# Expert 3x3 convolutions by pairs of rows: four combinations of rows in place of three taps a row

## The chip, the cores and the metric

The kernel runs on one core of one Trainium2 chip. The metric is the time of one execution on the device, in microseconds (us). The engines are PE (matrix products), ACT (activations), DVE (vector work), POOL (general vector work beside it) and SP (here a queue of DMA issues). Each works through its own instructions in order and waits on semaphores for the others. PE writes to eight banks of PSUM (512 f32 per partition each), which ACT and DVE read.

## The reference

Four images of 64 channels, 56 x 56, pass through four layers.

```python
x = L0(x)   # 3x3 convolution with sign weights, in 36 groups of 16 inputs;
            # each group's sum is divided by 16, clipped to -16..15 and rounded; the sum of groups is wrapped to 8 bits
x = L1(x)   # attention over all 3136 pixels, q and k of 8 channels; gamma * out + x
x = L2(x)   # depthwise 3x3, bn, relu, cut; pointwise 64x64, bn, relu, cut
x = L3(x)   # experts:
#   logits = mean(x) @ router_w.T + router_b;  the two best of 8 experts, gates from the softmax
#   shared = silu(bn(conv1x1(x, shared_w)))
#   per chosen expert: h = silu(bn(conv3x3(x, w1[e], pad 1)))      64 -> 128 channels
#                      y = bn(conv1x1(h, w2[e]))                  128 -> 64
#   out = shared + sum(gate * y) + x
```

## The kernel before

An image is held as 128 partitions: 64 channels of the upper 28 rows and 64 of the lower 28. The stages of the program follow one another: a first round (image 0's L0, and the preparation of all weights), and then for each image b an attention and a round. A round b does L2 and the router of image b, L0 and the q, k, v products of image b + 1, and the experts of image e = b - 1. So the experts of image 0 run in round 1, of image 1 in round 2, of image 2 in round 3 (which has no L0), and of image 3 in a tail behind everything.

The order within a round is written out by hand. A round is 72 blocks (`BLOCKS`), and each engine's `image_round` goes through the blocks in order and issues what belongs to each: L0's steps (`MAINS`, `SUMS`, spread over `SPAN` = 58 blocks), the taps of the depthwise convolution and the steps of the router (`PLANS`), the q, k, v products (`QK_AT`, `V_AT`), and one block of an expert's convolution (`conv`).

L0 is 72 steps. PE makes a step in a pair of banks (`main_step`, L848), ACT rounds it to int16 (`round_step`, L673), DVE clips it (`clip`, L1238), and PE sums it into a bank (`sum_step`, L862). Steps, the q and k products, the v products, the pointwise and the shared products take turns on a ring of two pairs of banks of `work` (`RINGS`, `ring_free`). When a q or k product holds a place, it is freed only when DVE has subtracted (L1287).

An expert's convolution works on 7 rows of both halves at a time (`ROWS`, columns 7 x 56 = 392), 8 such pairs per image (4 row chunks x 2 experts). The image is copied into two arrays (`copy_x3`, L535): x3_h holds the channels in partitions 0 to 63 and the same one column further in 64 to 127, and x3_v the same one row further. So a product over 128 partitions makes two taps at once. Nine taps take four such products for each half and one over 64 partitions for both halves: nine blocks a pair, in the order `ORDER`. Every block is two products that fill the two halves of PE's columns. Behind a pair's halves ACT applies silu from PSUM (`silu`, L733), PE multiplies with w2 (`w2`, L1034), and DVE adds bias, shared part and residual per chunk (`total`, L1426 and L1430). The conv uses acc banks 1 and 2, w2 bank 3.

```python
ORDER = ((0, 0), (0, 1), (0, 2), (1, 0), (None, 4), (0, 3), (1, 1), (1, 2), (1, 3))
BPP = len(ORDER)
BLOCKS = NPAIRS * BPP
```

DVE weighs the chosen expert's weights (`weigh_expert`, L1406 to L1408) in the last third of the round of the image itself. The weights are transposed in the first round (`setup`, blocks 26 to 41, PE L823 and L826, DVE L1215 and L1216). SP's queue issues all loads and copies in order: `copy_x3`, then `im2col` of the next image, loads of x and of tiles, `halo`, and the stores of the image before. POOL works in the attentions: it scales v (L628) and splits the next image into three bf16 parts (L645, L647). The attention is 25 tiles; in each PE makes 7 energy blocks on the four `work` banks, DVE takes the row maxima (L1254), ACT the exponentials (L696).

## Time and profile before

| what | value |
|---|---|
| time, median of 3 runs | 1095.69 us (1094.7 to 1099.49) |
| the profiled execution's own time | 1099.43 us |
| its span, first to last instruction | 1097.5 us |
| mean granted clock of PE | 0.947 |
| busy over the span: PE, DVE, ACT, POOL | 963.5, 787.0, 816.5, 151.0 us |
| instructions | 20461 |

The durations of this document come from the profiled execution, whose own time lies 1.93 us above its span. Busy times are sums over stages with different limits, so the stages are read one by one. A share of the clock of 1.00 is 2.4 GHz and 0.50 is 1.2 GHz.

### The profile page before, as it was taken

What the parts mean: (1) busy time and instruction counts of PE and PEld (TensorE: products, weight loads), DVE (VectorE), ACT (ScalarE), POOL (GpSimd) and SP (SyncE); (2) the same over time, 40 slices, a digit from 0 to 9 for tenths busy, and PEclk for the clock granted to TensorE, in tenths of its full rate; (3) what the DMA queues carried; (4) which work ended last, traced back from release to release, by engine and by line L of the source; (5) the groups of instructions that cost most, each with busy time, mean ns of one, the idle gap of its engine ahead of it and who ended that gap; (6) DMA issues with size and microseconds to landing.
All of it is one profiled execution on the core that took longest, in us unless ns stands there. A gap on an engine that the chain in (4) does not pass through costs nothing.

```text
span 1097.5 us, 20461 instructions
## 1 busy us (share of the span) xinstructions
PE 963.5 (88%) x7128; PEld 402.9 (37%) x7128; DVE 787.0 (72%) x2006; ACT 816.5 (74%) x1971; POOL 151.0 (14%) x290
## 2 busy tenths in 40 slices
PE   0679699998777899998889899988889899999998
PEld 0336333333333233344443233344444333343333
DVE  7457699996866999968554999958554899965200
ACT  0477799997776899977775899976775899943311
POOL 0000045220000352210000352200000122210000
PEclk9979989998796899999999899999999899999999
DMA  7994006903435069022430668023420600002400
GB/s 240 288 317 125 20 1 239 289 1 87 132 107 124 1 210 305 14 69 77 122 77 9 129 230 268 1 54 86 128 76 9 130 1 1 2 2 56 96 15 15
DMA packets 97828, 113.98 MB, mean 104 GB/s; under 512 B 8430, under 2 KB 93950, under 8 KB 97726
## 3 DMA queue, kind: packets, MB, share of 16 engines
q1 hardware_dynamic: 95264, 109.79, 35.6%
q10 hardware_dynamic: 2462, 2.89, 0.8%
q8 instruction: 56, 0.92, 0.4%
q14 instruction: 46, 0.38, 0.1%
HBM read 51.12 MB, written 48.11 MB: 90 GB/s over the span
## 4 chain that ended last, share of the span: by engine, by line
ACT 37%; PE 34%; issue 15%; DVE 10%; DMA 1%; SPq 1%; POOL 0%; DVEq 0%; ACTq 0%; POOLq 0%
ACT probs L696 26%; PE acc L1018 12%; PE work L848 6%; ACT rounded L673 5%; PE acc L917 3%; DVE probs L1287 3%; PE acc L862 2%; ACT probs L680 2%; PE acc L1012 2%; PE acc L1034 2%; PE work L876 2%; ACT factor L701 2%; PE work L906 2%; DVE rounded L1238 1%; DVE dw_y L1332 1%
## 5 line engine op out<-in xcount | busy, mean ns | idle before, releaser
L696 ACT ACTIVATE probs<-work,neg_max 128x448 f32<-128x448 f32 (+1 forms) x700 | 434.6, 648 | 13.2 <-DVE neg_max L1254 13.2
L1254 DVE TENSOR_REDUCE neg_max<-work 128x1 f32<-128x448 f32 (+1 forms) x700 | 393.5, 616 | 8.2 <-PE work L906 8.2
L917 PE MATMUL acc<-probs,rounded 128*64 128x448 f32 (+3 forms) x1600 | 336.3, 502 | 2.3 <-POOL rounded L628 2.2
L673 ACT ACTIVATE rounded<-work 128x784 int16<-128x784 f32 x288 | 226.4, 819 | 95.3 <-PE work L848 89.3
L906 PE MATMUL work<-k,q 96*64 96x448 bf16 x1372 | 248.5, 381 | 21.2 <-ACT probs L696 9.7
L628 POOL TENSOR_TENSOR rounded<-v_bias,v_factor 128x256 f32<-128x256 f32 (+1 forms) x200 | 108.1, 561 | 816.5 <-DVE v_factor L1271 816.5
L848 PE MATMUL work<-front,w_lhs 96*64 96x392 bf16 x1152 | 161.6, 370 | 61.4 <-DVE probs L1287 22.5
L1238 DVE TENSOR_SCALAR rounded<-rounded 128x784 bf16<-128x784 int16 x288 | 101.8, 360 | 127.7 <-ACT rounded L673 126.7
L906 PEld LDWEIGHTS work<-k,q 96*64 96x64 bf16 x1372 | 78.5, 109 | 284.3 <-ACT probs L696 272.7
L696 ACT ACTIVATION_READ_ACCUMULATOR probs<-work,neg_max 128x1 f32 (+1 forms) x700 | 154.3, 220 | 0.0
L1018 PE MATMUL acc<-x_hv,chosen 128*64 128x392 f32 x768 | 153.0, 497 | 0.7 <-DVE x_pad L1319 0.6
L917 PEld LDWEIGHTS acc<-probs,rounded 128*64 128x64 f32 (+1 forms) x1600 | 117.2, 139 | 33.2 <-issue 8.3
L848 PEld LDWEIGHTS work<-front,w_lhs 96*64 96x64 bf16 x1152 | 63.7, 118 | 139.3 <-issue 48.0
L733 ACT ACTIVATE probs<-acc,chosen 128x392 f32<-128x392 f32 x64 | 43.2, 675 | 85.8 <-PE acc L1018 85.7
L862 PE MATMUL acc<-rounded,sel 128*64 128x392 bf16 x576 | 95.1, 367 | 4.8 <-DVE probs L1245 3.3
L1018 PEld LDWEIGHTS acc<-x_hv,chosen 128*64 128x64 f32 x768 | 55.8, 137 | 39.8 <-issue 31.4
L1332 DVE SCALAR_TENSOR_TENSOR dw_y<-x_pad,dw_w,dw_y 128x784 f32<-128x784 f32 x64 | 64.6, 1028 | 0.0
L1426 DVE SCALAR_TENSOR_TENSOR shared<-acc,b_gated,shared 128x392 f32<-128x392 f32 x16 | 9.8, 614 | 73.6 <-PE acc L1034 73.6
L862 PEld LDWEIGHTS acc<-rounded,sel 128*64 128x64 bf16 x576 | 36.4, 119 | 53.8 <-issue 26.8
L1287 DVE SCALAR_TENSOR_TENSOR probs<-work,qk_bias,probs 96x784 f32<-96x784 f32 x30 | 30.7, 1029 | 31.1 <-ACT probs L680 31.0
L680 ACT ACTIVATE probs<-work,qk_bias_m,part_mask 96x784 bf16<-96x784 f32 x30 | 29.8, 999 | 23.2 <-PE work L876 23.2
L1018 PE MATMUL acc<-front,chosen 128*64 128x392 f32 x256 | 45.3, 496 | 0.0
(193 smaller groups left out, 639.7 us busy)
## 6 DMA issues: line engine op xcount, KB each, us to landing
im2col<-parts SPq DMA_DIRECT2D x72, 609.0 KB, 7.7
front<-im2col SPq DMA_DIRECT2D x288, 152.2 KB, 2.8
x_hv<-x SPq DMA_DIRECT2D x24, 406.0 KB, 8.4
front<-x SPq DMA_DIRECT2D x8, 406.0 KB, 8.5
out<-shared SPq DMA_DIRECT2D x32, 98.0 KB, 2.2
xf<-in_x SPq DMA_DIRECT2D x6, 406.0 KB, 10.2
x_hv<-in_L_conv_w ACTq DMA_DIRECT2D x1, 2304.0 KB, 14.5
k<-in_L_conv_w ACTq DMA_DIRECT2D x1, 256.0 KB
```

What stands on the lines that cost most here:

```text
L628: pool.tensor_tensor(v_scaled[0:rows, odd, lo:hi], vt, f, ALU.mult).then_inc(v_ready, 1)
L673: act.activation(rounded[:, m % RING], ring_banks(b, "main", m), ACT.Copy).then_inc(round_done, 1)
L696: act.activation(probs[0:rows, odd, u], work[0:rows, energy_bank(t % TURN, u), 0:KEYS], ACT.Exp, bias=neg_max[0:rows, odd, u:u + 1], accum ...
L848: mm = pe.matmul(out[C * half:C * half + C, h], w0_lhs[:, g, half, :], img[:, h, :, 0:W], start=True, stop=True)
L862: mm = pe.matmul(acc[C * h:C * h + C, l0_bank(b, s), 0:CH], sel[:], clipped[:, j % RING, h], start=(g == 0), stop=(g == NPAIR - 1))
L906: mm = pe.matmul(work[r:r + C, energy_bank(t % TURN, u), 0:KEYS], queries[:, t * P + r:t * P + r + C], rhs, start=True, stop=True)
L917: mm = pe.matmul(acc[C * h:C * h + C, s, 0:n], v_scaled[0:rows, odd, u, :], probs[0:rows, odd, u, at:at + n], start=(t == 0), stop=(t == N ...
L1018: mm = pe.matmul(acc[C * part:C * part + C, CONV_BANK + half, 0:CH], chosen[:, e % 2, ex, to:to + C], taps(src, slice(0, P), at, c + NSUB ...
L1238: dve.tensor_scalar(clipped[:, m % RING], rounded[:, m % RING], QMIN, QMAX, ALU.max, ALU.min)\
L1254: dve.tensor_reduce(neg_max[0:rows, t % 2, u:u + 1], work[0:rows, energy_bank(t % TURN, u), 0:KEYS], AX.X, ALU.max, negate=True).then_inc( ...
L1287: dve.scalar_tensor_tensor(out=rest[:, i % 2], in0=ring_banks(b, "qk", i)[0:QROWS], scalar=qk_bias[:, w:w + 1], in1=h1[:, i % 2], op0=ALU. ...
L1332: dve.scalar_tensor_tensor(out=dw_y[:, r0:r0 + n], in0=src, scalar=w, in1=dw_y[:, r0:r0 + n], op0=ALU.mult, op1=ALU.add).then_inc(tap_done, 1)
```

## The change

Two output rows are made at a time from four input rows. With rows r0 to r3 (the row above, the two rows, the row below) and the weight rows g0, g1, g2 of a 3x3 kernel, four products are made: p0 = (r0 - r2) by g0, p1 = (r1 + r2) by (g0 + g1 + g2) / 2, p2 = (r2 - r1) by (g0 - g1 + g2) / 2, p3 = (r3 - r1) by g2. The upper row is p0 + p1 + p2, and the lower row p1 - p2 + p3. Each p is a sum over three columns, of which two are made in one product over 128 partitions, and the third of two planes together in a block of products over 64 partitions each (`ORDER`). So a unit of four or three pairs of rows of both halves (448 or 336 columns) is six blocks, and an image 8 units, 48 blocks.

- POOL makes the four planes from x3 (`plane`): for the first three images in tiles 10 to 13 of the next attention, for the last one in front of the tail. Two of them are staged in `x2_pad`, two in `dw_y`. SP copies each in four DMAs (`copy_planes`) into one array; `front` holds it for the last image. x3 gets a halo row at each end by two DMAs (`halo_x3`).
- ACT copies p1 and p2 from PSUM (`copy_sum`), DVE makes their sum and difference (`mix`), adds p0 and p3 from PSUM (`row_of_pair`), and ACT applies silu to both rows at once, from SBUF.
- For the first two images p0 and p3 use the banks of p1 and p2, behind the copies; for the last two they have two banks of `work` of their own (`plane_bank`), and the ring has one place in round 3 and the tail (`DEPTH`).
- Rounds 1 to 3 and the tail have 48 blocks; L0's steps lie in 38 of them in rounds 1 and 2. The first round and round 0 keep 72. The small products of cuts, logits and gates take places of the ring in rounds 1 and 2.
- The shared product reads x3 itself; its second half stands at block 2.
- The weights of the first three images are weighed in tiles 1 to 5 of the next attention, those of the last image at block 45 of round 3.
- In the first round DVE combines the rows of the weights (blocks 22 and 30), and PE makes 12 transposing products per expert in place of 10.

```diff
+PLANES = ((0, 2), (1, 2), (2, 1), (3, 1))
+PLANE_ORDER = (1, 2, 0, 3)
...
+UNIT_PAIRS, UNIT_AT = (4, 3, 4, 3), (0, 4, 7, 11)
+NU = len(UNIT_PAIRS)
+NUNITS = NU * TOPK
+UNIT = 2 * UNIT_PAIRS[0] * W
+
+ORDER = ((1,), (1, 2), (2,), (0,), (0, 3), (3,))
+BPU = len(ORDER)
+BLOCKS = {b: STEPS if b < 1 else NUNITS * BPU for b in range(-1, B + 1)}
+SPAN = {b: 58 if b < 1 else 38 for b in range(-1, B)}
+LATE = {b: (5, 4, 3) if b < 1 else (3, 2, 2) for b in range(-1, B)}
...
+    Plan(tuple(1 + 8 * k // 5 for k in range(2 * KK)), 29, 30, 32, (34, 35), 38, 40, 41, 43, 43),
+    Plan(tuple(1 + 8 * k // 5 for k in range(2 * KK)), 29, 30, 32, (34, 35), 38, 40, 41, 43, 43),
+    Plan(tuple(1 + 4 * k // 3 for k in range(2 * KK)), 25, 26, 29, (31, 33), 37, 39, 41, 43, 45),
...
+TINY_IN_RING = (1, 2)
+DEPTH = {b: 2 if b < B - 1 else 1 for b in range(-1, B + 1)}
...
+        def plane_bank(e, p):
+
+            if p in (1, 2):
+                return acc[:, CONV_BANK + p - 1]
+            return acc[:, CONV_BANK + p // 3] if e < B - 2 else work[:, 2 + p // 3]
...
+            def copy_planes(e, k):
+
+                sp.wait_ge(planes_made, e * 4 + k + 1)
+                if k == 0 and 0 < e < B - 1:
+                    sp.wait_ge(conv_mm, e * NUNITS * NCOPY)
+                for copy in range(2):
                     for h in range(2):
...
             for b in range(B):
                 if b > 0:
-                    copy_x3(b - 1)
+                    halo_x3(b - 1)
                 if b < B - 1:
                     im2col(b + 1)
+                if b > 0:
+                    for k in range(4):
+                        copy_planes(b - 1, k)
...
+            def plane(e, k):
+
+                p = PLANE_ORDER[k]
+                i, j = PLANES[p]
+                if k == 0:
+                    pool.wait_ge(x3_halo_in, 32 * (e + 1))
+                one, other = (x3[:, e % 2, y:y + HROWS - 1:2, 1:1 + W] for y in (i, j))
+                pool.tensor_tensor(staged[k][:, :, 1:1 + W], one, other, ALU.add if p == 1 else ALU.subtract).then_inc(planes_made, 1)
...
+            def copy_sum(e, k, i):
+
+                n, at = 2 * UNIT_PAIRS[k // TOPK] * W, e * NUNITS + k
+                act.wait_ge(conv_mm, NCOPY * at + i + 1)
+                if at > 0 and i == 0:
+                    act.wait_ge(mix_done, at)
+                act.activation(copied[:, i, 0:n], plane_bank(e, 1 + i)[:, 0:n], ACT.Copy).then_inc(copy_done, 1)
+
+            def silu(e, k):
+                ex, n, at = k % TOPK, 4 * UNIT_PAIRS[k // TOPK] * W, e * NUNITS + k
+                act.wait_ge(pair_done, 2 * at + 2)
+                act.activation(hidden[:, k % 2, 0:n], hidden[:, k % 2, 0:n], ACT.Silu,
...
+            def expert_block(e, m):
+                k, n = divmod(m, BPU)
+                if n == 1 and k > 0:
+                    silu(e, k - 1)
+                if n in (2, 3):
+                    copy_sum(e, k, n - 2)
...
+                if i < 2 and at > 0:
+                    if e < B - 2:
+                        pe.wait_ge(pair_done, 2 * at - 1 + i)
+                    else:
+                        pe.wait_ge(copy_done, 2 * at - 1 + i)
+                if i in (3, 4):
+                    if e < B - 2:
+                        pe.wait_ge(copy_done, 2 * at + i - 2)
+                    elif at > 0:
+                        pe.wait_ge(pair_done, 2 * at + i - 4)
...
+            def mix(e, k):
+
+                n, at = 2 * UNIT_PAIRS[k // TOPK] * W, e * NUNITS + k
+                dve.wait_ge(copy_done, 2 * at + 2)
+                if at > 1:
+                    dve.wait_ge(w2_mm, at - 1)
+                got = hidden[:, k % 2]
+                dve.tensor_tensor(got[:, 0:n], copied[:, 0, 0:n], copied[:, 1, 0:n], ALU.add)
+                dve.tensor_tensor(got[:, n:2 * n], copied[:, 0, 0:n], copied[:, 1, 0:n], ALU.subtract).then_inc(mix_done, 1)
+
+            def row_of_pair(e, k, i):
+
+                n, at = 2 * UNIT_PAIRS[k // TOPK] * W, e * NUNITS + k
+                dve.wait_ge(conv_mm, NCOPY * at + 3 + i)
+                dve.wait_ge(mix_done, at + 1)
+                got = hidden[:, k % 2, n * i:n * i + n]
+                dve.tensor_tensor(got, plane_bank(e, 3 * i)[:, 0:n], got, ALU.add).then_inc(pair_done, 1)
+
+            def expert_block(e, m):
+                k, n = divmod(m, BPU)
+                if n == 0 and k > 0:
+                    row_of_pair(e, k - 1, 1)
+                if n == 4:
+                    mix(e, k)
+                if n == 5:
+                    row_of_pair(e, k, 0)
+                if k > 1 and k % 2 == 0 and n == 4:
+                    total(e, k // 2 - 1)
...
                 for t in range(NT):
+                    if b > 0 and t in (1, 2):
+                        weigh_expert(b - 1, t - 1, 0)
+                    if b > 0 and t in (3, 4):
+                        weigh_expert(b - 1, t - 3, 1)
+                    if b > 0 and t == 5:
+                        gate_biases(b - 1)
```

## Rows read from the trace of the kernel before

**Rows 1.** Windows, all engines, by stage: length, busy us (instructions), granted clock, DMA.
```profile
0.00:136.40 136.40, 84.33 (x802) 47.63 (x802) 81.28 (x238) 74.03 (x92) 2.46 (x30) 0.92 0.67 199
...
256.80:358.00 101.20, 77.54 (x622) 33.97 (x622) 70.62 (x159) 72.83 (x94) 0.00 (x0) 0.76 0.48 122
358.00:477.40 119.40, 114.18 (x741) 41.45 (x739) 111.16 (x302) 115.29 (x378) 40.49 (x70) 0.96 0.39 122
477.40:603.40 126.00, 111.71 (x996) 54.24 (x994) 76.72 (x167) 88.67 (x116) 0.00 (x0) 1.00 0.29 77
...
722.90:851.90 129.00, 113.38 (x996) 55.04 (x994) 76.77 (x167) 89.53 (x116) 0.00 (x0) 0.99 0.28 75
...
972.50:1034.90 62.40, 60.93 (x391) 23.46 (x382) 30.83 (x61) 21.05 (x29) 0.00 (x0) 1.00 0.30 64
1034.90:1097.50 62.60, 57.36 (x372) 21.86 (x368) 6.26 (x10) 12.66 (x18) 0.00 (x0) 0.97 0.07 17
```

**Rows 2.** Timeline of PE in the tail, one pair: start, us, what.
```profile
1079.39 0.83 PE L1034 MATMUL acc<-probs,chosen 128*64 128x392 f32 x4
1080.05 0.83 PE L1018 MATMUL acc<-front,chosen 128*64 128x392 f32 x4
1080.81 0.89 PE L1012 MATMUL acc<-front,chosen 64*64 64x392 f32 x8
1081.63 4.83 PE L1018 MATMUL acc<-front,chosen 128*64 128x392 f32 x28
1086.29 0.83 PE L1034 MATMUL acc<-probs,chosen 128*64 128x392 f32 x4
```

**Rows 3.** Groups by line, round 1 (477.4 to 603.4): busy us, mean ns, idle before.
```profile
L673 ACT ACTIVATE rounded<-work 128x784 int16<-128x784 f32 x70 | 55.6, 819 | 19.5 <-PE work L848 17.5 <-PE acc L862 1.8
...
L1238 DVE TENSOR_SCALAR rounded<-rounded 128x784 bf16<-128x784 int16 x72 | 25.8, 361 | 33.2 <-ACT rounded L673 32.7
...
L1332 DVE SCALAR_TENSOR_TENSOR dw_y<-x_pad,dw_w,dw_y 128x784 f32<-128x784 f32 x16 | 16.5, 1028 | 0.0
...
L733 ACT ACTIVATE probs<-acc,chosen 128x392 f32<-128x392 f32 x16 | 10.8, 673 | 6.5 <-PE acc L1018 6.5
...
L725 ACT ACTIVATE shared<-work,vecs,bn_scale 128x784 f32<-128x784 f32 x2 | 1.9, 1000 | 1.4 <-PE work L993 1.4
...
L1316 DVE TENSOR_TENSOR x_pad<-acc,x_pad 128x1344 f32<-128x1344 f32 x1 | 1.6, 1559 | 3.7 <-PE acc L917 3.7
...
L1406 DVE TENSOR_SCALAR chosen<-table,stat 128x640 f32 x2 | 1.1, 554 | 0.4 <-issue 0.4
...
L1319 DVE TENSOR_TENSOR x_pad<-acc,x_pad 128x224 f32<-128x224 f32 x1 | 0.4, 383 | 0.0
```

**Rows 4.** Waits in round 0 (256.8 to 358): us, times, longest.
```profile
ACT rounded L673 <- PE work L848: 14.4, 15, 4.8
...
PEld work L848 <- DVE probs L1287: 8.7, 4, 2.5
```

**Rows 5.** Windows of 5 us in round 0, all engines.
```profile
280.00:285.00 5.00, 2.60 (x36) 1.21 (x34) 5.00 (x10) 3.52 (x5) 0.00 (x0) 1.00 0.50 143
285.00:290.00 5.00, 4.43 (x38) 1.49 (x32) 3.85 (x8) 2.61 (x4) 0.00 (x0) 0.52 0.36 96
```

**Rows 6.** Waits in round 3 and the tail: us, times, longest.
```profile
DVE stat L1338 <- PE acc L957: 6.2, 2, 3.4
...
ACT shared L725 <- DMA out<-shared: 5.0, 1, 5.0
...
DVE dw_y L1329 <- DMA x_pad<-x_pad: 3.7, 1, 3.7
```

**Rows 7.** Groups of POOL by form, whole span.
```profile
L645 POOL TENSOR_TENSOR xf<-xf,parts 128x504 f32<-128x504 f32 x6 | 6.6, 1107 | 0.5
```

**Rows 8.** Timeline of round 3, the queue of SP.
```profile
1009.25 10.63 SPq L535 DMA_DIRECT2D front<-x  x8
```

**Rows 9.** Groups of DVE by line, 75 to 105 us.
```profile
L1215 DVE COPY table<-acc 128x512 f32<-128x512 f32 x8 | 5.5, 684 | 0.5 <-PE acc L823 0.5
```

More of the change, by code:

```diff
@@ L173, in ring_order @@
     if delayed:
-        items += [("shared", 0), ("shared", 1)]
-    for m in range(BLOCKS):
+        items.append(("shared", 0))
+    for m in range(BLOCKS[b]):
         if ahead:
             items += [("main", j) for j in MAINS[b][m]]
-        if b >= 0 and m in PLANS[b].pw:
+        if delayed and m == 2:
+            items.append(("shared", 1))
+        if b in TINY_IN_RING and m == PLANS[b].cut0:
+            items.append(("tiny", 0))
+        if 0 <= b < B and m in PLANS[b].pw:
             items.append(("pw", PLANS[b].pw.index(m)))
+        if b in TINY_IN_RING:
+            items += [("tiny", 1 + i) for i, at in enumerate((PLANS[b].cut1, PLANS[b].logit, PLANS[b].gate)) if m == at]
         if ahead:
@@ L184, in ring_order @@
     return items
-RINGS = {b: ring_order(b) for b in range(-1, B)}
-RINGS[B] = [("shared", 0), ("shared", 1)]
+RINGS = {b: ring_order(b) for b in range(-1, B + 1)}
 LEAD, TRAIL = HALF % P, -HALF % P
@@ L425, in ring_free @@
                 nc.tensor.wait_ge(v_done, NSUB * (b + 1) + k + 1)
+            if before == "tiny" and k < 2:
+                nc.tensor.wait_ge(cut_step, b * 6 + 3 * k + 3)
+            if before == "tiny" and k == 2:
+                nc.tensor.wait_ge(route_step, b * 5 + 1)
+            if before == "tiny" and k == 3:
+                nc.tensor.wait_ge(gate_done, b + 1)
         def v_bank(b, s):
@@ L657, in _ @@
                 pool.wait_ge(v_ready, b * (2 * NT) + 2 * NT)
+            for k in range(4):
+                plane(B - 1, k)
         @block.scalar
@@ L1012, in conv @@
-                            mm = pe.matmul(acc[C * part:C * part + C, CONV_BANK + h, 0:CH], chosen[rows, e % 2, ex, to:to + C],
-                                           taps(img_v, rows, (2 - h) * PITCH + 2, c + NSUB * h), start=False, stop=False)
-                    return
-                src, at = ((img_h, 0), (img_h, PITCH), (img_h, 2 * PITCH), (img_v, 2))[tap]
-                for part in range(2):
-                    to = HID * tap + C * part
-                    mm = pe.matmul(acc[C * part:C * part + C, CONV_BANK + half, 0:CH], chosen[:, e % 2, ex, to:to + C],
-                                   taps(src, slice(0, P), at, c + NSUB * half), start=(tap == 0), stop=(tap == 3))
@@ L1020, in conv @@
-                if n == HALF_DONE[half]:
+                            to = HID * (4 + i // 3) + C * part
+                            mm = pe.matmul(plane_bank(e, p)[C * part:C * part + C, 0:cols], w[rows, ex, to:to + C],
+                                           plane_rows(e, p, rows, 2 - h, r0, n), start=(p in (2, 3)), stop=(p in (0, 1)))
+                else:
+                    p, = ORDER[i]
+                    for part in range(2):
+                        to = HID * p + C * part
+                        mm = pe.matmul(plane_bank(e, p)[C * part:C * part + C, 0:cols], w[:, ex, to:to + C],
+                                       plane_rows(e, p, slice(0, P), 0, r0, n), start=(p in (0, 1)), stop=(p in (2, 3)))
@@ L1497, in _ @@
                 image_round(b)
-            for c in range(NSUB):
-                total(B - 1, c)
+            for m in range(BLOCKS[B]):
+                expert_block(B - 1, m)
+            row_of_pair(B - 1, NUNITS - 1, 1)
+            total(B - 1, NU - 1)
 def kernel(**inputs):
```

385 lines of the change are left out of this document (212 added, 173 removed).

## The prediction

> **What bounds the kernel now.** I read the table of stages first, then the groups of instructions and the waits of each stage. The stages follow each other without overlap: a first round (136.4 us), four attentions (the second takes 119.4), a round behind each (round 0 to round 3), and a tail. Only rounds 1 and 2 (126.0 and 129.0 us), round 3 (62.4) and the tail (62.6) hold the expert convolutions [rows 1], so the change has 380 us to act on. In rounds 1 and 2 PE is busy 111.71 and 113.38 us and has the full clock, with ACT at 88.67 and DVE at 76.72 in round 1: PE sets the pace and the other two wait. Round 0 is the same round without convolutions: no engine is over 78 us busy, yet it takes 101.2 us [rows 1]. That stage shows what is lost in the chain itself: PE makes a step, ACT rounds it, DVE clips it, PE sums it, and only two pairs of banks carry it. ACT waits there for PE 14.4 us, and PE for a bank that DVE has yet to read 8.7 us [rows 4]. Round 3 and the tail are convolutions with little beside them: PE 60.93 of 62.4 and 57.36 of 62.6 [rows 1].
>
> **PE's saving.** In the tail one pair (nine blocks and one w2) takes 1086.29 - 1079.39 = 6.90 us. Seven whole blocks take 4.66, so 0.666 each; w2 takes 0.66; the whole block ahead of a half-row block 0.76; the half-row block 0.82 [rows 2]. A unit after the change has the same mean columns (448 and 336, mean 392), and four whole and two half-row blocks: 2 x 0.666 + 2 x 0.76 + 2 x 0.82 + 0.66 = 5.15 us. That is 1.75 us less per unit and 14.0 us per image, four images.
>
> **What the change puts on DVE and ACT.** No row shows the new additions. Two rows of tensor-tensor additions bound them: 1559 ns for 1344 elements and 383 ns for 224 [rows 3], so 1.05 ns an element, and 0.559 us at 392. A unit has two mixes and two additions with PSUM: 2.24 us, 17.9 us per image. For ACT the slope between 784 and 392 elements of silu is (1000 - 673) / 392 = 0.834 ns, so a copy of 392 costs 819 - 327 = 492 ns [rows 3]. A unit has two copies and one silu of 784 (1000 ns) in place of two of 673: 0.64 us more, 5.1 per image.
>
> **Rounds 1 and 2.** PE falls to 111.71 - 14.0 = 97.7 us; ACT rises to 88.67 + 5.1 = 93.8; DVE to 76.72 + 17.9, less 1.1 of expert weighing that moves away, 93.5. Three engines of one chain are then equally loaded, and the 72 rounding steps are packed into 38 blocks in place of 58. Two stages bound the loss. With the idle time that PE has in round 1 now (126.0 - 111.7 = 14.3) the round is 112 us. With the idle time that ACT has in round 0 (101.2 - 72.8 = 28.4) on top of ACT's new work it is 122. Neither end is nearer: ACT's copies and silus can fill some of round 0's gaps, but four small products now also take a place in the ring, and each waits for DVE. I take the middle, 117: 9 less. By the same sum round 2 lies between 115 and 123 (113.38 - 14.0 + 15.6, and 89.53 + 5.1 + 28.4), so 119, 10 less. Together -19, bounds -28 and -10.
>
> **Round 3.** DVE was busy 30.83 us of 62.4 [rows 1] and becomes 48.7, which is more than PE's 60.93 - 14.0 = 46.9. DVE is in order here: it still waits for the halo of x2 (3.7 us) and for the answers of the two cuts (6.2) [rows 6]; behind the last taps stand the relu on ACT, the reductions, the router and the weighing, with unit additions between them that hold up these short steps and are held up by them. I estimate the remaining waits at 12 to 18 us from these rows and the two relus of some 1 us each; 48.7 with these gives 61 to 67. So the 14 us that PE saves are spent: +2, bounds -7 (waits of only 6) and +7.
>
> **The tail.** 14.0 us less on PE; ACT needs 2.0 and DVE 2.9 us per unit (with a total each second unit) against PE's 5.15, and planes 0 and 3 have banks of their own here, so PE stays the bound. Against it: the second shared product now waits for the first silu, as the ring has one place; that silu already waits 5.0 us for the stores of the image before [rows 6], which cost nothing as long as PE ran on. PE now reaches the second product after one small product and three blocks, some 2.5 us, and is held about 3. The last unit ends with a row addition and a silu of 672 elements in place of 392 (+0.7), and a total that falls between mix and row addition can hold w2, about 1 in all. So -9.3, bounds -13.3 and -5.
>
> The planes of the last image are made by POOL, 784 elements each. By the row of 504 elements at 1107 ns [rows 7] that is 1.7 us, 7 for four. Eight DMAs of x3 took SP 10.63 us [rows 8]; sixteen of half the size lie between 10.6 and 21. The last relu of x3 must come some 25 us ahead of the tail's fourth block; in a round 3 of 64 us it does, barely. If DVE were quicker there, up to 5 us of this would show, which caps what a short round 3 can give. For the earlier images planes are made in tiles 10 to 13 of an attention that has 25 tiles of 4.8 us, behind POOL's splits and SP's im2col; loads of the next tiles queue behind them on SP, with some 50 us left. I take nothing; if that cover went, round 1 would start late by those loads.
>
> **First round.** DVE gets six passes of 768 elements (0.95 each by the slope above, 5.7) to combine the weights. Per expert it takes five evacuations in place of two: now 512 elements at 0.684 [rows 9] and 128, which is 0.28 by the same slope; then four of 128 and one of 256 (0.42). That is 0.57 more, 4.6 in all. So 10.3 us come into blocks 22 to 42 of the stage's 72. DVE is idle 55 us of the stage but largely while inputs load, so half shows: +5, bounds 0 and 10.3.
>
> **Attentions 1 to 3.** The weighing moves there: two of 768 elements (0.554 x 768 / 640 = 0.66 [rows 3]) and small pieces that I put at as much again, about 2.5 us in tiles 1 to 5. ACT is the bound (115.29 of 119.4) and DVE has 8.2 us idle, 0.33 per tile [rows 1]; up to 0.66 in one tile exceeds this, the four banks between them cover part. I take 0.8 each, +2.5 in all, bounds 0 and 7.5. Round 0 loses the weighing, off its chain: nothing.
>
> **Sum.** -19 + 2 - 9.3 + 5 + 2.5 = -18.8 us. The profiled execution took 1099.43 us (span 1097.5), so 1080.6 for that one; it was 3.7 above the median of the runs shown, 1095.69, and against that the forecast is 1077. About 0.5%, 5.5 us, can be told from no change.
>
> **Rivals.** (1) PE's saving comes through whole: rounds 1 and 2 give 14 each, round 3 gives 7.4, the tail 13.3, the rest hides: 1047. For it: PE is the bound of each of these stages now, and DVE and ACT idle 37 to 49 us in round 1. Against it: both then stand within 5 us of PE.
>
> (2) The other side: the pair additions hold PE's banks. In rounds 1 and 2 planes 0 and 3 share the banks of planes 1 and 2, so a unit's first two blocks wait for DVE's additions of the unit before, and these stand in DVE's queue behind the clip of the last step and a tap. From the last block that chain is a rounding (0.82), a clip (0.36), a tap (1.03) [rows 3] and the addition (0.56), 2.8 us; one block with its steps, some 2.2 us, covers it. If DVE lags and the cover goes, each of eight units costs up to 2.8. The forecast is gone from 1.2 us per unit beyond it (9.4 per round); at 2 us the time is 1077 + 32 = 1109. For it: PE already waits on DVE in round 0 [rows 4]; against it: if ACT sets the pace, a block takes 2.4 us and covers the chain.
>
> (3) The clock. In round 0 a stretch in which PE was busy only 2.60 of 5 us is followed by 5 us at a granted 0.52 [rows 5], the lower of the two levels (1.2 and 2.4 GHz), and the stage averages 0.76 [rows 1]. If rounds 1 and 2 went that way, PE's 97.7 us would be 128 at 0.76, and both rounds end 9 to 11 us above my figures: 1077 + 21 = 1098. Against it: convolutions fill PE there; it is still about 83% busy. The Trainium skill, page "TensorE: Matmul & The Clock Gate", section "Part 1: The HAM clock gate (the "warmup" mystery)", says that the throttled rate is the default and that activity releases it, which speaks against a change that takes work off PE and adds waits to it; by it the time would be 1098 in place of 1077.
>
> **Chances.** Forecast 0.56 (own range 1060 to 1092), (1) 0.18, (2) 0.14, (3) 0.12. The range 1052 to 1100 leaves out the far part of (1) and most of (2). Faster than 1090.2: nearly all of the forecast and (1), 0.71. Slower than 1101.2: (2), 0.13. Within: 0.16.
>
> **What would show it.** Rounds 1 and 2 near 117 us with PE about 98 busy, ACT 94, DVE 93; DVE additions of 392 near 0.56 us; round 3 not shorter, DVE its bound; the tail near 53 with a PE wait on ACT's first shared silu; the first round some 5 us longer. Rounds near 112 or 126, a half clock in them, or a round 3 of 55 would make me wrong.

## The result, and the profile after

The new kernel takes 1115.01 us (median of 4 runs, 1112.89 to 1117.09) against 1097.59 of the kernel before on the same chip: a ratio of 1.016, 95% interval 1.0124 to 1.0195. It is slower; 1077 was forecast. The profiled execution took 1115.14 us, its span 1113.0.

In the tables of this part a stage is cut at two instructions: an attention begins with its first row maximum (L1254 before, L1375 after), a round with the residual addition (L1316, L1439). This lies about 1 us beside the cuts of [rows 1].

| stage | before | forecast | after |
|---|---|---|---|
| first round | 137.4 | 142.4 | 143.7 |
| attention 0 | 119.5 | 119.5 | 118.4 |
| round 0 | 102.1 | 102.1 | 104.3 |
| attentions 1 to 3 | 359.1 | 361.6 | 362.6 |
| **round 1** | 125.8 | 116.8 | **132.9** |
| **round 2** | 128.8 | 118.8 | **132.8** |
| round 3 and tail | 125.0 | 117.7 | 118.4 |

Windows of the kernel after by stage, columns as in [rows 1], with which they compare one by one (the tail begins with the last image's shared product, L993 there and L1089 here):

```profile
0.00:142.70 142.70, 87.90 (x834) 49.41 (x834) 89.31 (x266) 74.04 (x92) 2.79 (x34) 0.90 0.65 190
...
262.10:365.40 103.30, 78.74 (x618) 36.01 (x620) 69.16 (x151) 72.97 (x94) 0.00 (x0) 0.75 0.32 88
365.40:487.30 121.90, 117.05 (x752) 42.38 (x750) 113.78 (x310) 116.32 (x378) 47.13 (x74) 0.95 0.50 147
487.30:619.30 132.00, 105.20 (x923) 47.78 (x921) 90.41 (x191) 92.75 (x123) 0.00 (x0) 0.95 0.28 73
740.70:872.60 131.90, 105.43 (x923) 46.78 (x921) 90.38 (x191) 94.13 (x124) 0.00 (x0) 0.94 0.28 74
994.60:1060.80 66.20, 52.76 (x327) 16.08 (x323) 49.94 (x89) 24.93 (x37) 7.27 (x4) 0.95 0.27 60
1060.80:1113.00 52.20, 45.52 (x306) 13.96 (x304) 22.64 (x42) 16.81 (x26) 0.00 (x0) 0.96 0.09 22
```

In round 1 ACT and DVE are about as busy as forecast (93.8 and 93.5), but PE is busy 105.2 us in place of 97.7, the round is 15 us longer than the 117 forecast, and no engine fills it: PE stands still for 27 us of it, ACT for 39, DVE for 42. The prices of additions and copies were right. Groups of round 1 after, by form:

```profile
L1585 DVE TENSOR_TENSOR probs<-acc,probs 128x448 f32<-128x448 f32 x8 | 4.9, 616 | 0.0
L1585 DVE TENSOR_TENSOR probs<-acc,probs 128x336 f32<-128x336 f32 x8 | 4.0, 501 | 0.6 <-PE acc L1118 0.5 <-PE acc L1124 0.2
...
L1576 DVE TENSOR_TENSOR probs<-probs 128x448 f32<-128x448 f32 x4 | 2.5, 618 | 0.0
...
L807 ACT ACTIVATE probs<-acc 128x448 f32<-128x448 f32 x8 | 4.3, 541 | 0.1
...
L807 ACT ACTIVATE probs<-acc 128x336 f32<-128x336 f32 x8 | 3.4, 441 | 3.7 <-PE acc L1124 3.2 <-PE acc L1118 0.5
```

An addition takes (616 + 501) / 2 = 559 ns, a copy 491; from [rows 3] 559 and 492 were worked out.

Round 1 splits at the end of its last x1 (L1249 before, L1370 after). Up to there it holds the 72 rounding steps, the taps and 40 of the 48 blocks (the **main part**); behind it stand the last queries, keys and values and the last blocks (the **end part**). Windows of the two parts, before and after:

```profile
478.50:590.20 111.70, 98.85 (x881) 48.98 (x874) 71.58 (x159) 81.26 (x107) 0.00 (x0) 1.00 0.32 86
590.20:604.30 14.10, 12.16 (x110) 4.64 (x106) 6.00 (x11) 6.99 (x8) 0.00 (x0) 1.00 0.03 7
```

```profile
487.30:600.40 113.10, 93.58 (x823) 42.08 (x821) 78.89 (x163) 83.54 (x111) 0.00 (x0) 0.97 0.32 84
600.40:620.20 19.80, 12.13 (x104) 5.78 (x100) 12.38 (x31) 9.42 (x12) 0.00 (x0) 0.83 0.05 12
```

The main part gained nothing, and the end part lost 5.7 us. In the end part one wait stands out. Timeline of PE there, then of DVE (start, length, instruction, in brackets the idle time and what ended it):

```profile
603.56 0.79 PE L1124 MATMUL acc<-planes,chosen 128*64 128x336 f32 x4
609.05 1.40 PE L1118 MATMUL acc<-planes,chosen 64*64 64x336 f32 x8 [4.71 <-DVE probs L1585]
...
612.87 1.80 PE L1124 MATMUL acc<-planes,chosen 128*64 128x336 f32 x7
```

```profile
604.64 1.96 DVE L1408 SCALAR_TENSOR_TENSOR probs<-work,qk_bias,probs 96x784 f32<-96x784 f32 x2
606.67 0.97 DVE L1414 TENSOR_TENSOR k<-probs 96x784 bf16<-96x784 f32 x1
607.61 0.97 DVE L1414 TENSOR_TENSOR q<-probs 96x784 bf16<-96x784 f32 x1
608.50 0.50 DVE L1585 TENSOR_TENSOR probs<-acc,probs 128x336 f32<-128x336 f32 x1
```

PE wants the bank of plane 3 for the next unit. The addition that empties it takes 0.50 us, its products were done by 601, but in DVE's order it stands behind the last chain of queries and keys. DVE is not slow here: it has the wrong thing first. Then the clock falls. Windows around the wait at 609 and around another one, of 2.83 us, at 517.7:

```profile
512.00:517.70 5.70, 2.87 (x27) 0.92 (x24) 4.88 (x10) 2.75 (x4) 0.00 (x0) 1.00 0.32 85
518.30:521.70 3.40, 3.40 (x20) 1.87 (x18) 1.01 (x3) 1.33 (x2) 0.00 (x0) 0.50 0.50 138
602.00:607.00 5.00, 1.60 (x12) 0.43 (x12) 4.67 (x15) 3.49 (x6) 0.00 (x0) 1.00 0.20 46
607.10:613.90 6.80, 4.85 (x49) 3.46 (x51) 2.84 (x7) 3.16 (x4) 0.00 (x0) 0.50 0.00 0
```

As in [rows 5], PE has stood still for much of a stretch each time, and then works at the lower of its two levels. Not every such stretch is followed by it, as an experiment below shows. Over round 1 some 14 us are at the lower level, over round 2 some 17; before it was none and 3.4.

For the main part the chain of work tells more than any wait. Its shares of the main part by engine and line, before and after (the view cuts the lines off):

```profile
by line: PE acc L1018 16.8%; PE work L848 13.8%; issue 10.4%; ACT rounded L673 8.5%; PE acc L862 5.9%; DVE probs L1287 5.5%; ACT probs L680 4.5%; PE acc L1012 3.7%; DVE dw_y L1332 3.5%; PE work L876 3.2%; PE acc L1034 3.1%; DVE rounded L123
```

```profile
by line: ACT rounded L746 14.0%; issue 12.3%; PE work L941 9.6%; DVE dw_y L1457 6.0%; PE acc L955 5.6%; PE acc L1124 5.0%; PE acc L1118 4.7%; DVE probs L1408 4.5%; DVE rounded L1359 4.4%; PE work L969 3.2%; DVE probs L1585 2.9%; ACT probs L
```

Convolutions (L1018 and L1012; L1124 and L1118) fall from 20.5% of 111.7 us, 22.9, to 9.7% of 113.1, 11.0. Others took their place: ACT's roundings (9.5 to 15.8 us), the taps (3.9 to 6.8), the new additions (3.3 for L1585, some 3.6 for the mixes) and more. Summed over all lines of this chain, PE's part falls by 17 us (56.2 to 39.2), DVE's grows by 16 (19.9 to 36.0), and ACT's stays (23.2 and 24.2). The path changed engines, from PE to DVE.

### The profile page after: what moved, and what is told of

It reads as the page before. It is cut to its first block, busy times and chain, and to the rows that moved or that the text cites. A ratio compares the mean times of both kernels' runs of the same rounds, so it can differ in the third digit from the quotient of the medians.

```text
span 1113.0 us, 20340 instructions
## 1 busy us (share of the span) xinstructions
PE 938.1 (84%) x6904; PEld 378.0 (34%) x6904; DVE 863.4 (78%) x2158; ACT 835.6 (75%) x2003; POOL 178.4 (16%) x310
## 4 chain that ended last, share of the span: by engine, by line
PE 36%; ACT 28%; DVE 20%; issue 12%; DMA 3%; SPq 1%; POOL 0%; ACTq 0%; DVEq 0%; POOLq 0%
ACT probs L769 18%; PE acc L1010 8%; PE work L941 5%; ACT rounded L746 5%; PE work L999 5%; DVE neg_max L1375 3%; PE acc L1124 3%; DVE dw_y L1457 3%; PE acc L955 3%; DVE probs L1408 2%; PE acc L1118 2%; PE work L969 2%; PE work L1124 2%; DVE rounded L1359 2%; ACT probs L753 2%
## 5 line engine op out<-in xcount | busy, mean ns | idle before, releaser
L1375 DVE TENSOR_REDUCE neg_max<-work 128x1 f32<-128x448 f32 (+1 forms) x700 | 392.3, 616 | 3.2 <-PE work L999 3.1
L941 PE MATMUL work<-front,w_lhs 96*64 96x392 bf16 x1152 | 166.2, 373 | 64.7 <-DVE probs L1408 21.8
L769 ACT ACTIVATION_READ_ACCUMULATOR probs<-work,neg_max 128x1 f32 (+1 forms) x700 | 149.0, 213 | 0.0
L955 PE MATMUL acc<-rounded,sel 128*64 128x392 bf16 x576 | 102.1, 374 | 7.2 <-DVE probs L1366 6.7
L1124 PE MATMUL acc<-planes,chosen 128*64 128x448 f32 (+1 forms) x320 | 71.9, 528 | 4.9 <-DVE probs L1585 4.3
L812 ACT ACTIVATE probs<-probs,chosen 128x896 f32<-128x896 f32 (+1 forms) x24 | 24.9, 1037 | 43.8 <-DVE probs L1585 43.7
L1118 PE MATMUL acc<-planes,chosen 64*64 64x448 f32 (+1 forms) x320 | 36.8, 531 | 11.4 <-DVE probs L1585 11.4
L969 PE MATMUL work<-x_pad,wqk 64*64 64x392 f32 x240 | 30.9, 587 | 9.3 <-DVE x_pad L1370 3.7
L1576 DVE TENSOR_TENSOR probs<-probs 128x448 f32<-128x448 f32 (+1 forms) x32 | 19.2, 599 | 22.9 <-ACT probs L807 22.9
```

What stands on the lines that cost most here:

```text
L769: act.activation(probs[0:rows, odd, u], work[0:rows, energy_bank(t % TURN, u), 0:KEYS], ACT.Exp, bias=neg_max[0:rows, odd, u:u + 1], accum ...
L941: mm = pe.matmul(out[C * half:C * half + C, h], w0_lhs[:, g, half, :], img[:, h, :, 0:W], start=True, stop=True)
L955: mm = pe.matmul(acc[C * h:C * h + C, l0_bank(b, s), 0:CH], sel[:], clipped[:, j % RING, h], start=(g == 0), stop=(g == NPAIR - 1))
L1118: mm = pe.matmul(plane_bank(e, p)[C * part:C * part + C, 0:cols], w[rows, ex, to:to + C], plane_rows(e, p, rows, 2 - h, r0, n), start=(p i ...
L1124: mm = pe.matmul(plane_bank(e, p)[C * part:C * part + C, 0:cols], w[:, ex, to:to + C], plane_rows(e, p, slice(0, P), 0, r0, n), start=(p i ...
L1375: dve.tensor_reduce(neg_max[0:rows, t % 2, u:u + 1], work[0:rows, energy_bank(t % TURN, u), 0:KEYS], AX.X, ALU.max, negate=True).then_inc( ...
```

## The experiments

Where a kernel leaves work out, its expectation says so. Times are medians, ratios are to the kernel before on the same chip with 95% intervals. Rounds 1 and 2 are given as main + end part, from one profile of each kernel. Stages that an edit leaves alone differ between these profiles (the first round took 140.9 to 143.7 us, round 0 102.3 to 106.0), so 1 or 2 us in one stage tell little.

| kernel | us | ratio | round 1 | round 2 |
|---|---|---|---|---|
| before | 1097.6 | 1 | 111.7 + 14.1 | 114.7 + 14.1 |
| after | 1115.0 | 1.016 (1.0124 to 1.0195) | 113.1 + 19.8 | 113.7 + 19.1 |
| thin additions | 1108.6 | 1.0099 (1.0079 to 1.0118) | 109.8 + 18.9 | 111.0 + 18.1 |
| thin copies | 1110.3 | 1.0109 (1.0085 to 1.0132) | 109.1 + 20.3 | 111.7 + 20.2 |
| thin convolutions | 1114.9 | 1.0141 (1.0099 to 1.0184) | 111.5 + 19.1 | 116.6 + 19.1 |
| all three thin | 1096.9 | 0.998 (0.9959 to 1.0002) | 104.1 + 16.4 | 109.6 + 17.1 |
| thin taps | 1105.8 | 1.0065 (1.0039 to 1.0091) | 106.9 + 19.6 | 109.1 + 19.6 |
| router late | 1115.6 | 1.016 (1.0134 to 1.0187) | 111.7 + 21.0 | 111.2 + 21.0 |
| router early | 1135.9 | 1.0339 (1.0317 to 1.0361) | 126.2 + 19.8 | 125.5 + 19.8 |
| steps in 42 blocks | 1124.5 | 1.0236 (1.0214 to 1.0258) | 121.9 + 13.4 | 129.3 + 12.9 |
| sums later | 1116.8 | 1.0175 (1.0135 to 1.0215) | 113.6 + 19.3 | 117.3 + 20.6 |
| **row first** | 1105.0 | 1.0064 (1.0034 to 1.0094) | 110.0 + 16.5 | 113.7 + 16.4 |
| row first, router late | 1109.2 | 1.0107 (1.0067 to 1.0147) | 111.1 + 17.0 | 112.6 + 16.9 |
| row first, sums later | 1114.6 | 1.0133 (1.0089 to 1.0176) | 115.7 + 16.5 | 116.8 + 16.4 |
| row first, mix on POOL | 1105.2 | 1.0071 (1.0051 to 1.009) | 113.6 + 15.6 | 114.1 + 15.6 |
| row first, taps wide | 1115.4 | 1.0146 (1.0115 to 1.0176) | 107.2 + 24.6 | 111.9 + 24.1 |
| row first, 35 blocks | 1125.6 | 1.023 (1.0187 to 1.0274) | 118.0 + 19.4 | 118.9 + 19.5 |
| row first, spread | 1102.0 | 1.0046 (1.0029 to 1.0063) | 111.5 + 16.5 | 113.8 + 16.4 |

**Is it one engine's work?** Additions, copies and convolutions were thinned, each by itself.

```
-  n, at = 2 * UNIT_PAIRS[k // TOPK] * W, e * NUNITS + k               # in mix and row_of_pair
+  n, at = 2 * UNIT_PAIRS[k // TOPK] * W if e > 1 else 16, e * NUNITS + k
```

> The new kernel (1115.0 us) with the four VectorE additions of a unit cut to 16 of their 448 or 336 columns for the convolutions of the images 0 and 1, so in the rounds 1 and 2 alone; the rest of those pairs of rows is left uncombined, which the output shows. Theory A (the additions on VectorE hold TensorE, by the shared banks and by VectorE coming late with everything else): some 4.4 us per unit pair of VectorE and 8 us of TensorE's waits per round go, the rounds 1 and 2 come to 118 to 123 us from 132.9 and 132.8, the kernel to 1091 to 1099. Theory B (the router in the middle of the last chain of queries and keys costs 5 us a round): only what the additions delay there goes, 1108 to 1112. Theory C (the rounding steps are packed too tightly into 38 blocks): 1110 to 1115.

> The new kernel with ScalarE's two copies of a unit cut to 16 columns in the rounds 1 and 2 alone (the other columns of the sums are left as they were, so the output is not the reference's). Theory A': ScalarE is what the chain waits for; some 0.4 us twice per unit go, 6 us a round, and the kernel comes to 1101 to 1106. Theories A, B and C: ScalarE had 39 us of idle time in each round, 1111 to 1115.

 Its edit is the same line of `copy_sum`.

Additions gave 6.4 us, far less than theory A and within what B left for them; copies gave 4.7, a microsecond more than others left, half of theory A'. The convolutions were thinned with `n = n if e > 1 else 1` at the head of `conv`:

> The new kernel with the convolutions of the rounds 1 and 2 on 112 columns per product in place of 448 or 336 (the rest of the four planes is left uncomputed; copies, additions, silu and second products keep their size). It takes some 28 us of TensorE's work out of each of these rounds (25.0 and 12.6 us busy in 40 of 48 blocks of round 1, three quarters of it or a little less). Theory D (TensorE's work still sets the rounds): 132.9 and 132.8 fall to 105 to 110 each, the kernel to 1062 to 1072. Theory C (72 rounding steps in 38 blocks are a chain over TensorE, ScalarE and VectorE that has the same length however little the convolutions take): 123 to 129 each, 1098 to 1108.

Theory D fell, and C, too, had expected 7 us or more: the median is the same, and the interval reaches down to a gain of some 6 us. Less work left PE than was expected. A product takes 292 and 320 ns on average (some of them at half clock) in place of 529 and 521, so the convolutions keep PE busy for 18.7 us of round 1's main part in place of 37.6. Windows of round 1's two parts in that kernel:

```profile
485.50:596.90 111.40, 82.60 (x825) 42.08 (x821) 78.88 (x163) 82.70 (x111) 0.00 (x0) 0.90 0.32 85
596.90:616.00 19.10, 12.57 (x102) 6.32 (x100) 12.32 (x31) 9.42 (x12) 0.00 (x0) 0.50 0.05 12
```

PE is busy 83 us of 111 in the main part, and at half clock through the whole end part: what is taken from PE comes back as idle time, and then as a slower clock. In all 41 us of round 1 and 58 of round 2 are at half clock, so the total does not tell what the same kernel would take at full clock. The stretch up to round 1's first x1 does, as there the clock is nearly full; it is shown in the kernel after, then with thin convolutions:

```profile
487.30:518.40 31.10, 25.11 (x207) 10.41 (x205) 19.74 (x42) 20.96 (x28) 0.00 (x0) 1.00 0.40 108
```

```profile
485.50:514.90 29.40, 20.11 (x205) 9.55 (x203) 19.63 (x42) 20.46 (x28) 0.00 (x0) 0.97 0.41 114
```

PE is busy for 5.0 us less, and the stretch is only 1.7 us shorter. All three edits at once:

> The new kernel with convolutions on 112 columns and copies and additions on 16 in the rounds 1 and 2, all at once (of the experts' pairs of rows most is left uncomputed). One by one they gave 0, 4.7 and 6.4 us. Theory H (the chain runs over whichever engine is left, so it is short only when all are): the rounds come near the 104.3 us of round 0, which has the same 72 steps, taps and router and no experts: main parts of 98 to 104 in place of 113, the kernel 1085 to 1098. Theory E (the 72 steps and the taps by themselves take the main part): 107 to 111 in each, 1103 to 1111.

```profile
488.50:592.60 104.10, 78.14 (x825) 40.25 (x821) 69.42 (x164) 78.39 (x111) 0.00 (x0) 0.94 0.34 91
592.60:609.00 16.40, 10.82 (x100) 5.75 (x100) 9.64 (x31) 8.89 (x12) 0.00 (x0) 0.63 0.06 15
```

Of the experts silu, the second products and half of the convolutions' time on PE are left, and round 1 still takes 120.5 us (24 of them at half clock) and round 2 126.7 (34). The forecast wanted 117 and 119 with the experts in. Theory H holds for the kernel's time and for round 1, and misses in round 2: together the three give more (18.1 us) than one by one (0, 4.7 and 6.4, in all 11.1), though the 7 us between are little more than the scatter of these medians. That the rest is the steps' own chain, as theory E has it, is argued and not shown. In round 0, without any experts, that chain takes 96.6 us to its last x1, 45 of them at half clock.

**The taps.** `n = 1 if b in (1, 2) else n` in `tap`:

> The new kernel with VectorE's 18 depthwise taps on 56 of their 784 columns in the rounds 1 and 2 (the other rows of the depthwise product are left as they were). Some 15 us of VectorE's work leave each round. Theory G (the taps, one in 1.6 blocks, stand in VectorE's order between a rounding and its clip, and that sets the pace): the main parts fall from 113 to 100 to 104 us, the kernel to 1091 to 1099. Theory E (the chain waits elsewhere): 109 to 113 us, 1108 to 1115.

9.2 us, 5 to 6 a round: between the theories. VectorE's taps are on the path as much as any one kind of the experts' work, for 3.9 us of the chain before and 6.8 after.

**The router and the plan.** Two edits of the plan of rounds 1 and 2:

```
-  Plan(tuple(1 + 8 * k // 5 ...), 29, 30, 32, (34, 35), 38, 40, 41, 43, 43)
+  Plan(tuple(1 + 8 * k // 5 ...), 29, 30, 32, (34, 35), 38, 44, 45, 47, 47)      # router late
+  Plan(tuple(1 + 6 * k // 5 ...), 22, 23, 25, (27, 28), 31, 33, 34, 36, 36)      # router early
```

> The new kernel with the router of the rounds 1 and 2 put behind the last product of queries and keys: logits at block 44, best two at 45, gates at 47 in place of 40, 41 and 43; nothing is left out. Theory B: the 5.5 us that the part behind the last x1 lost come back in each round, 1103 to 1107. Theories A and C: the router was beside the chain and now prolongs the end of the round, or changes nothing, 1113 to 1118.

> The new kernel with the depthwise taps of the rounds 1 and 2 at one in 1.2 blocks in place of 1.6, and with all that follows them 7 blocks earlier: logits at block 33, best two at 34, gates at 36; nothing is left out. Theory B: the router no longer stands in the last chain, 1103 to 1107. Theory A: the taps press VectorE's additions in the first 22 blocks, and what the end wins is lost there: 1112 to 1120. Theory C: 1110 to 1116.

Theory B fell: with the router out of the last chain, on either side, the end part keeps 19.8 to 21 us. Taps at one in 1.2 blocks, with cuts and router 7 blocks earlier, cost the main parts 12 to 13 us each, in theory A's direction but more than any theory allowed; which of the two did it is not shown. Wider taps, with the addition moved (next):

> The second row's addition ahead of the chain (1105.0 us), and the taps of the rounds 1 and 2 at one in 1.9 blocks in place of 1.6, so that they end at block 33, with the pointwise products at 39 and 40 and the router at 44, 45 and 47; nothing left out. Theory G: at one in 1.2 blocks the main parts took 13 us more; at 1.9 they fall by 3 to 6 us each, and the end takes 1 to 3 of it back: 1097 to 1102. Theory E: the main parts stay at 110 to 113, the end grows, 1106 to 1113.

The main parts fell by 2 to 3 us and the end parts grew by 8, as the pointwise products and cuts now stand there: theory G in direction, no gain.

**The addition behind the last chain.** The second row is added behind the clips of the unit's last block, for images 0 and 1. This moves the additions of seven units in each round, not only the one behind the last chain:

```
   # VectorE, image_round, behind the clips of block m
+  if 0 <= e < 2 and m % BPU == 5 and m < BLOCKS[b] - 1:
+      row_of_pair(e, m // BPU, 1)
```

> The new kernel with VectorE's addition of a unit's second row one place earlier in its program in the rounds 1 and 2: behind the clips of the unit's last block, ahead of what that block has of taps and of queries and keys; nothing is left out. Theory A2 (the addition stands behind the last chain of queries and keys, and TensorE waits for its bank): the wait of 4.70 us at 609.05 and the half clock behind it go, 5 to 8 us a round, 1099 to 1106. Theory E (that wait only takes the place of the chain's own latency): the part behind the last x1 stays at 19 to 20 us, 1112 to 1116.

Theory A2 holds: 10 us less, 1105.0. PE and DVE at the same place, timelines:

```profile
598.62 0.79 PE L1124 MATMUL acc<-planes,chosen 128*64 128x336 f32 x4
599.34 0.80 PE L1118 MATMUL acc<-planes,chosen 64*64 64x336 f32 x8
```

```profile
597.77 0.92 DVE L1585 TENSOR_TENSOR probs<-acc,probs 128x336 f32<-128x336 f32 x2
```

The wait of 4.71 us is gone, the end parts are 16.5 and 16.4 us, and the whole main part of round 1 has the full clock (1.00 granted, 110.0 us). Round 1 gains 6.5 us, and round 2 only 2.7 of the 5 to 8 expected in each: its main part stays at 113.7, 10 us of it at half clock. The end still lacks 2.4 us to the 14.1 of before. The wait of 2.83 us in round 1 is still there, now at 515.33, with PE as busy before it as in the kernel after, yet the clock stays full:

```profile
509.63:515.33 5.70, 2.87 (x27) 0.92 (x23) 4.88 (x10) 2.76 (x4) 0.00 (x0) 1.00 0.31 84
515.90:519.30 3.40, 3.29 (x33) 1.96 (x29) 2.00 (x6) 2.38 (x4) 0.00 (x0) 1.00 0.51 138
```

So such a wait does not by itself bring half clock, and the 3 us that round 1's main part gained with its full clock were not foreseen by theory A2: luck, as far as the runs show.

**Packing of the steps.** `SPAN` 42 or 35 in place of 38, and `LATE` (4, 3, 2) with `RING` 8 in place of (3, 2, 2) and 7:

> The new kernel with the 72 rounding steps of the rounds 1 and 2 over 42 blocks in place of 38 (1.71 a block in place of 1.89), nothing left out; the last x1 comes 4 blocks later, and 4 blocks fewer of convolutions are left behind it. Theory C: the steps find more of the convolutions between them; the main part takes the 4 blocks in, for some 2 to 4 us more than now, and the end shortens by 5 to 6: 1108 to 1112. Theory E (the end is a chain of its own latency, 14 us even before): 1115 to 1122.

> The second row's addition ahead of the chain, and the 72 steps of the rounds 1 and 2 over 35 blocks in place of 38; nothing left out. If the blocks set the pace (110.0 us over 38), the main parts fall by 8 us and the end grows by 3 blocks, some 4 us: 1095 to 1099. If the steps set it (the first three of four chunks took 87.1 us with 42 blocks and 86.6 with 38), the main parts stay within 2 us and the end grows by 1 to 3: 1105 to 1111.

> The new kernel with a sum one block later behind its step in the rounds 1 and 2 (4, 3 and 2 blocks in place of 3, 2 and 2), for which the ring of rounded steps has 8 places in place of 7; nothing left out. Theory C (the 72 steps of a round, packed into 38 blocks, leave too little between a step and its sum): the waits of 2.83 us at 517.70 and 1.03 at 545.50 and the half clock behind each go, 4 to 7 us a round, 1101 to 1107. Theory E (the chain only waits elsewhere, as it did when the convolutions were thinned): 1111 to 1117.

> The second row's addition ahead of the chain, and the sums one block later with 8 places besides. Theory C: both gains add up, since one is in the end part and one in the main part: 1091 to 1098, no slower than before. Theory E: 1103 to 1107.

None helped, and three were slower than every theory said. With 42 blocks the end shortens as theory C said, but the last quarter of the steps takes 34.8 us in place of 26.5; the router's steps now stand among them, which may be why. With 35 the main part grows too, from 110.0 to 118.0 us, a wait of 2.3 us for a DMA of im2col among it. With the 7 places kept, later sums lock the program up and there is no time; with 8 they shorten the first wait only from 2.83 to 2.31 us, and the main parts are no shorter (113.6 and 117.3). Theory C, that room between step and sum is lacking, fell.

**Two more.**

> The second row's addition ahead of the chain (1105.0 us alone), and the router behind the last queries and keys besides (no change alone). Theory B2 (the router did cost the end, but the addition hid it): the 16.5 us behind the last x1 fall to the 14.1 of before, 5 us in the two rounds, 1098 to 1102. Theory E: the router then prolongs the round's last stretch in place of its chain, 1104 to 1108.

> The second row's addition ahead of the chain, and the sum and the difference of the two copies on GpSimd in place of VectorE in the rounds 1 and 2, nothing left out. Theory A (VectorE's additions weigh by their time): 1.1 us a unit leaves VectorE, and the two rounds gain some 3 us each, as when the additions were thinned: 1097 to 1101. Theory F (GpSimd is slower at it, 1.1 us for 504 elements in its scaling of values, and its reads hold VectorE up): the banks come free 1 us later in each unit and VectorE's own operations beside it grow: 1108 to 1120.

The router's place gave nothing again (theory E, and a microsecond worse). With the mixes on POOL what DVE wins is lost, neither A nor F (whose 504 elements are POOL's splitting, not its scaling): its instructions take 1.10 and 1.12 us there, and DVE's clips beside them grow (last section).

**The first round and the second attention.** With the addition moved, the mixing of the weights is spread over blocks 17, 19, 21 and 27, 29, 31, in place of 22 and 30 with three operations each, and `weigh_expert` of image 0 runs at block 54 of round 0.

> The second row's addition ahead of the chain (1105.0 us), and besides: in the first round each of the mixings of the weights (three VectorE operations of 0.96 us, twice) stands two blocks from the next in place of at one place, and image 0's chosen weights are scaled at the end of round 0 in place of in the second attention; nothing left out. Theory I (the row of three mixings holds v's values, for which TensorE waits 4.64 us at 76.14, and the scaling lengthens an attention by 1.4 us): the first round falls by 3 to 5 us, the second attention by 1 to 1.5, the kernel to 1098 to 1101, level with the kernel before. Theory E (the waits move): 1103 to 1106.

1102.0 us, half a per cent above the kernel before, between the two theories. It is the lowest median of the new kernels that leave nothing out, but its interval overlaps that of row first. The second attention fell from 121.1 to 119.5, what it was before the change; in the kernels that leave it alone it takes 120.5 to 121.2. The first round's 140.8, after 142.3, shows nothing: kernels that leave it alone take 140.9 to 143.7. In the kernel after, PE's wait (4.64 us with the row first) stands behind the row of mixings; timelines of PE, then of DVE:

```profile
75.39 0.87 PE L941 MATMUL work<-front,w_lhs 96*64 96x392 bf16 x4 [3.87 <-DVE v_bias L1423]
```

```profile
70.32 0.95 DVE L1333 TENSOR_TENSOR planes<-planes 128x768 f32<-128x768 f32 x1
71.31 0.96 DVE L1334 TENSOR_TENSOR planes<-planes 128x768 f32<-128x768 f32 x1
72.30 0.96 DVE L1335 SCALAR_TENSOR_TENSOR planes<-planes 128x768 f32<-128x768 f32 x1
```

Spread out, that wait is 1.08 us; a wait ahead of it grew from 1.46 with the row first to 2.20, and the stage is at half clock for 27.3 us, against 23.9.

## Why the prediction was wrong

**The step that failed** is "Rounds 1 and 2", -19 us in the sum; they gave +11.1, so 30 of the 34.5 us between 1080.6 and 1115.14 are there. The busy times in it were right for ACT and DVE (93.8 and 93.5 forecast, 92.75 and 90.41 measured). Two terms failed, PE's busy time and the idle time put on top. Of the 15 us in round 1 half is the first, 105.2 us in place of 97.7, and half the second, 26.8 in place of the 19.3 that 117 left. The idle time was bounded by PE's 14.3 us of round 1 and ACT's 28.4 us of round 0; PE then had 27 us and ACT 39, each above its bound. Three things stand behind it.

First, PE's busy time was taken as the pace because PE was the busiest engine, 111.71 of 126.0 us [rows 1]. But convolutions were only 22.9 us of the chain in the main part. Shorten them, and a chain that hops over three in-order engines, for 72 steps, runs on over DVE and over ACT's roundings. Thinning any one of convolutions, copies, additions or taps moved the kernel by 0 to 9.2 us; thinning three at once still left round 1 above the forecast. The runs show that PE's saving does not shorten the rounds by as much (1.7 us for 5.0 where the clock was nearly full); how much of the rest the slower clock ate they do not. Round 0 was read for this, but only ACT's idle time was carried over, not its length: 94.4 us to the last x1 in the kernel before, with nothing of the experts in it, though 42 of them at half clock. A forecast main part of 117 - 14.1 = 103 left some 8 us above that for all their copies, additions and convolutions. The Trainium skill, page "Perfetto Trace Analysis", section "Identifying the Most-Contended Engine", names the engine of highest occupancy as the one to improve first, and sends the reader for TensorE to other measures than matmul time. Here PE had the highest matmul occupancy in the kernel after, too (93.58 of 113.1 us of the main part), and halving its time for convolutions left the median where it was; the measurement decides.

Second, one addition per round stood in DVE's order behind the last queries and keys, and PE waited 4.71 us for it. That is rival (2)'s mechanism, banks shared and emptied by DVE, but mostly once a round and not in each of eight units; elsewhere in round 1 the additions held PE four times, 0.4 to 1.6 us, which makes 7.8 us in all where the rival's 1109 took 16. Moving seven of a round's additions gave 10 us, 6 of them in the two end parts. This part of the cause is shown.

Third, **rival (3)**, the clock: granted 0.95 and 0.94, some 14 and 17 us of each round at half. With the additions moved, 3.4 us of round 1 and 10 of round 2 are left; with thin convolutions it was 41 and 58. PE was busy 11.65 us at half clock in round 1, so by an estimate some 5.8 of the 7.5 us between 105.2 and 97.7 are the clock's. That is the direction of the rule on the gate that the prediction takes from the Trainium skill, page "TensorE: Matmul & The Clock Gate", section "Part 1: The HAM clock gate (the "warmup" mystery)"; the rows agree. The rival's own sum is a little low: 97.7 / 0.76 is 128.6, 11.6 us above 117 and not 9 to 11.

**What held.** Round 3 took 66.2 us, +3.8 for +2, and the tail 52.2, -10.4 for -9.3, both within their bounds. DVE was busy 49.94 us of round 3 (48.7 forecast), and PE waited 5.4 us for the router's answer there. In the tail ACT waited for the stores, 4.8 us for the 5.0 of [rows 6], but PE was held 0.81 us at the second shared product and not 3. PE was busy 45.5 us there where the sum left 43.4, so the tail's total is right in part by luck. The row of ACT's wait:

```profile
ACT shared L798 <- DMA out<-shared: 4.8, 1, 4.8
```

The last four planes took POOL 7.3 us, 7 were worked out from [rows 7]. First round +6.3 for +5 (3.5 to 6.3 over the profiles of kernels that leave it alone), attentions 1 to 3 +3.5 for +2.5, within their bounds; the cause is shown for the second attention, and not for the first round. Round 0, for which nothing was forecast, took 2.2 us more, within the scatter of that stage. What stays open is how much of the main parts' loss is the chain and how much the clock, the 2.4 us that the end part still lacks, and how the 18.1 us of three thinned kinds of work divide among them, since they overlap.

## What to carry to other kernels

Busy shares tell which engine is fullest, not what the path runs over: take the chain of work, and sum what the edited lines hold of it as a first bound of what an edit can give. Here that bound (22.9 us) alone would not have warned: PE's lines lost 17 us of the chain, and DVE's took 16. So ask, too, which engine the path goes to next. Where a stage exists without the work in question (here round 0), compare its length, and its clock, with what is forecast for the stage with it. When a result moves from one engine's read to another's, look at what stands ahead of the new reader in program order at the end of each stage: the place of additions of 0.5 to 0.6 us cost this kernel 10 us, a part of them by the clock.

## What the runs showed of the hardware

While POOL made the last planes, DVE's additions with both inputs in SBUF took 1.70 and 2.17 us in place of 0.50. Of the two operations behind them the one that reads PSUM (L1562) kept its 0.67 us, and the one with both inputs in SBUF (L1566) took 1.58 in place of 0.68. Timeline of DVE in round 3 after, then of POOL:

```profile
1044.50 1.70 DVE L1576 TENSOR_TENSOR probs<-probs 128x336 f32<-128x336 f32 x1
1046.12 2.17 DVE L1577 TENSOR_TENSOR probs<-probs 128x336 f32<-128x336 f32 x1
1048.22 0.67 DVE L1562 SCALAR_TENSOR_TENSOR shared<-acc,b_gated,shared 128x448 f32<-128x448 f32 x1
1048.92 1.58 DVE L1566 SCALAR_TENSOR_TENSOR shared<-x,stat,shared 128x448 f32<-128x448 f32 x1
```

```profile
1042.74 3.10 POOL L716 TENSOR_TENSOR x_pad<-x 128x784 f32<-128x784 f32 x2 [50.69 <-DMA x<-x]
1045.80 4.22 POOL L716 TENSOR_TENSOR dw_y<-x 128x784 f32<-128x784 f32 x2
```

With the mixes on POOL, 11 clips of round 1 that overlapped one took 0.66 us on average and up to 1.06, against 0.36 for the 61 others; two operations of 784 elements with one input in PSUM kept their 1.03 us. Where DVE was first, POOL waited: at 595.83 a DVE operation with both inputs in SBUF kept its 0.96 us, and the POOL operation that began 0.1 us behind it took 1.62 in place of 0.89. The Trainium skill, page "SBUF — State Buffer", section "SBUF: two separate sides", tells of one port pair that VectorE and GpSimd lock in turn, for VectorE in its fast modes or with two SBUF inputs. The rows with two SBUF inputs agree with it; whether the clips, which have one, run in a fast mode no run here shows.
